# Edge sort of a four-layer graph network: 16-bit one-hots with the edge tile innermost, a paired prefix, and an earlier wait for the first dense products

### Which function is being tuned?

```python
edge_index = jnp.stack([src, dst])            # 50000 edges, dst sorted
# first layer, three times (l = 0, 1, 2):
hx = h @ lin_w[l]
msg = hx[row] * w[:, None] + ea               # row = src, w = dis[row] * dis[col]
out = jax.ops.segment_sum(msg, col, num_segments=n) + bias[l]
```

### Which lines change?

In the sort every one-hot is laid out with the edge tile as the innermost dimension, and the rank and the key are bf16 (the key of a block is made relative to the block once, ahead of the loop, `keys_b`; a repeated iota `iota_jt` is made once). POOL adds the one-hots of neighbouring tiles (`ohs_pair`), so that the prefix takes 9 products with ones (2025 columns) in place of 17 (3825 columns); TensorE waits for that sum (`s_pair`). The wait for the whole stage `scale` ahead of the first dense product is taken out; the wait of each unit for its own chunk of sources, which `dense` has already, remains.

```diff
@@ -157,11 +157,14 @@
         der_t = [cut(T0 + CW * 4 + 768 * k, FIELDS, 128) for k in range(len(TCH))]
         idx_i = cut(W0 + 3968, 3, TILES, dt=I32)
 
-        ohs = [cut(225 * k, JT, NB, dt=BF16) for k in range(2)]
-        vals = [cut(450 + 450 * k, JT, 2, NB, dt=BF16) for k in range(2)]
-        ohr = [cut(1350 + 1152 * k, JT, 128, dt=BF16) for k in range(2)]
+        ohs = [cut(225 * k, NB, JT, dt=BF16) for k in range(2)]
+        vals = [cut(450 + 450 * k, 2, NB, JT, dt=BF16) for k in range(2)]
+        ohr = [cut(1350 + 1152 * k, 128, JT, dt=BF16) for k in range(2)]
+        ohs_pair = [cut(W0 + 1088 + 1152 + 225 * k, NB, JT, dt=BF16) for k in range(2)]
         m32 = cut(3654, JT, NB)
-        rank = cut(4104, JT)
+        rank = cut(4104, JT, dt=BF16)
+        keys_b = cut(4880, NB, JT, dt=BF16)
+        iota_jt = cut(W0 + 1088, 128, JT, dt=BF16)
         filled = cut(4200, NB, NB)
         stage = [cut(4830 + 25 * k, 2 * NB, dt=BF16) for k in range(2)]
         slotr = cut(T0 + CW * 6, NB, 128, dt=BF16, parts=2 * NB)
@@ -201,13 +204,14 @@
             "chain_s", "mm_s", "flat_out", "flag_made", "passed"))
         norm_s, root_x, side_made, win_in = sem("norm_s"), sem("root_x"), sem("side_made"), sems("win_in", WGROUPS)
+        keyed = sem("keyed")
         kw_t, kw_c, der_s, der_c = sem("kw_t"), sem("kw_c"), sem("der_s"), sem("der_c")
         store, stored, full = sem("store"), sem("stored"), sem("full")
         pe_n, act_n, dve_n, pool_n = sem("pe_n"), sem("act_n"), sem("dve_n"), sem("pool_n")
         deg_turn, deg_row, deg_out, deg_back, acc1_in = sem("deg_turn"), sem("deg_row"), sem("deg_out"), sem("deg_back"), sems("acc1_in", CH)
 
...
-            "s_ohs", "s_pre", "s_mul", "s_rank", "s_ohr", "s_val", "s_slot", "s_col", "s_row", "s_rowc", "rows_out", "s_keep"))
+            "s_ohs", "s_pair", "s_pre", "s_mul", "s_rank", "s_ohr", "s_val", "s_slot", "s_col", "s_row", "s_rowc", "rows_out", "s_keep"))
         ea_in_s = sems("ea_in_s", 2)
             "e_oh", "e_z", "e_relu", "e_seg", "e_rows", "e_deg", "e_turn", "e_cols", "e_set"))
@@ -616,7 +620,7 @@
 
         @block.gpsimd
         def _(pool):
-            for q, n in ((pool_n, STEP0), (s_val, CRED), (s_keep, CRED), (e_deg, CRED)):
+            for q, n in ((pool_n, STEP0), (s_val, CRED), (s_pair, CRED), (s_keep, CRED), (e_deg, CRED)):
                 pool.sem_inc(q, n)
             pool.iota(iota_i, pattern=[[1, NP]], base=0, channel_multiplier=0).then_inc(consts, 1)
             pool.memset(ident[:, :], 0.0).then_inc(consts, 1)
@@ -634,10 +638,12 @@
 
             def make_values(b, par, nth, last):
                 pool.wait_ge(s_ohs, after(b))
+                pool.tensor_tensor(ohs_pair[par][:, :, 1:JT], ohs[par][:, :, 0:JT - 1], ohs[par][:, :, 1:JT], ALU.add)
+                pool.tensor_copy(ohs_pair[par][:, :, 0], ohs[par][:, :, 0]).then_inc(s_pair, 1)
                 pool.wait_ge(s_slot, after(b, back=2))
                 for k, f in ((0, SLO), (1, DLO)):
-                    ins = pool.tensor_tensor(vals[par][:, :, k, :], ohs[par],
-                                             kw[:, bass.ds(b * KW + f * JT, JT)].unsqueeze(2).to_broadcast([128, JT, NB]),
+                    ins = pool.tensor_tensor(vals[par][:, k, :, :], ohs[par],
+                                             kw[:, bass.ds(b * KW + f * JT, JT)].unsqueeze(1).to_broadcast([128, NB, JT]),
                                              ALU.mult)
                 ins.then_inc(s_val, 1)
                 if not is_first(b):
@@ -792,6 +798,7 @@
             link(dve.tensor_scalar(small[:, 2, :], small[:, 1, :], float(EP - WE), None, ALU.min))
             link(dve.tensor_copy(starts[:, :], small[0:1, 2, :]))
             assert links[0] == START_CHAIN
+            dve.tensor_copy(iota_jt, iota[:, 0:128].unsqueeze(2).to_broadcast([128, 128, JT])).then_inc(keyed, 1)
 
             def step(ph, name, ins):
                 tick("dve", ph, name, ins)
@@ -900,8 +907,7 @@
                 dve.wait_ge(s_val, after(b, back=2))
                 dve.wait_ge(s_mul, after(b, back=2))
                 dve.wait_ge(s_pre, after(b, back=2))
-                dve.tensor_tensor(ohs[par], iota[:, bass.ds(b * 32, NB)].unsqueeze(1).to_broadcast([128, JT, NB]),
-                                  kw[:, bass.ds(b * KW + KEY * JT, JT)].unsqueeze(2).to_broadcast([128, JT, NB]),
+                dve.tensor_tensor(ohs[par], iota_jt[:, 0:NB, :], keys_b[:, bass.ds(b, 1), :].to_broadcast([128, NB, JT]),
                                   ALU.is_equal).then_inc(s_ohs, 1)
 
             def column(b, par):
@@ -915,18 +921,23 @@
                 if not last:
                     buckets_of(b + 1, 1 - par)
                 dve.wait_ge(s_pre, after(b))
-                dve.tensor_tensor(m32, ohs[par], ps[:, 512 * par:512 * par + JT * NB].rearrange("p (j s) -> p j s", s=NB),
+                dve.tensor_tensor(m32.rearrange("p j s -> p s j"), ohs[par], ps[:, 512 * par:512 * par + JT * NB].rearrange("p (s j) -> p s j", j=JT),
                                   ALU.mult).then_inc(s_mul, 1)
                 dve.wait_ge(s_mul, after(b))
-                dve.tensor_reduce(rank, m32, AX.X, ALU.add).then_inc(s_rank, 1)
+                with nc.allow_low_precision(reason="one term of each sum is not zero, and ranks over 256 match nothing"):
+                    dve.tensor_reduce(rank, m32, AX.X, ALU.add).then_inc(s_rank, 1)
                 dve.wait_ge(s_rank, after(b))
                 dve.wait_ge(s_slot, after(b, back=2))
-                dve.tensor_tensor(ohr[par], iota[:, 0:128].unsqueeze(1).to_broadcast([128, JT, 128]),
-                                  rank.unsqueeze(2).to_broadcast([128, JT, 128]), ALU.is_equal).then_inc(s_ohr, 1)
+                dve.tensor_tensor(ohr[par], iota_jt, rank.unsqueeze(1).to_broadcast([128, 128, JT]),
+                                  ALU.is_equal).then_inc(s_ohr, 1)
                 if not is_first(b):
                     column(b - 1, 1 - par)
 
             dve.wait_ge(kw_c, 2 * WGROUPS)
+            block_key = iota[:, 0:32 * NB].rearrange("p (b k) -> p b k", k=32)[:, :, 0:1]
+            dve.tensor_tensor(keys_b, kw[:, :].rearrange("p (b f j) -> p b f j", f=FIELDS, j=JT)[:, :, KEY, :],
+                              block_key.to_broadcast([128, NB, JT]), ALU.subtract).then_inc(keyed, 1)
+            dve.wait_ge(keyed, 2)
             buckets_of(0, 0)
             over_blocks(dve, sort_block)
             column(NB - 1, 0)
@@ -1686,10 +1697,11 @@
                 at_ps = 512 * par
                 pe.wait_ge(s_ohs, after(b))
                 pe.wait_ge(s_mul, after(b, back=2))
-                flat_ones = ohs[par].rearrange("p j s -> p (j s)")
-                pe.matmul(ps[:, at_ps:at_ps + JT * NB], lower_b[:, :], flat_ones, start=True, stop=False, skip_group_check=True)
-                for d in range(1, JT):
-                    last = pe.matmul(ps[:, at_ps + d * NB:at_ps + JT * NB], ones_b[:, :], flat_ones[:, 0:(JT - d) * NB],
+                ranks = ps[:, at_ps:at_ps + JT * NB].rearrange("p (s j) -> p s j", j=JT)
+                pe.matmul(ranks, lower_b[:, :], ohs[par], start=True, stop=False, skip_group_check=True)
+                pe.wait_ge(s_pair, after(b))
+                for d in range(1, JT, 2):
+                    last = pe.matmul(ranks[:, :, d:JT], ones_b[:, :], ohs_pair[par][:, :, 0:JT - d],
                                      start=False, stop=(d == JT - 1), skip_group_check=True)
                 last.then_inc(s_pre, 1)
 
@@ -1699,8 +1711,8 @@
                 pe.wait_ge(s_val, after(b))
                 pe.wait_ge(s_col, after(b, back=2))
                 for j in range(JT):
-                    last = pe.matmul(ps[:, at_ps:at_ps + 2 * NB], ohr[par][:, j, :],
-                                     vals[par][:, j, :, :].rearrange("p a s -> p (a s)"), start=(j == 0), stop=(j == JT - 1))
+                    last = pe.matmul(ps[:, at_ps:at_ps + 2 * NB].rearrange("p (a s) -> p a s", a=2), ohr[par][:, :, j],
+                                     vals[par][:, :, :, j], start=(j == 0), stop=(j == JT - 1))
                 last.then_inc(s_slot, 1)
 
             def turn_rows(b, par):
@@ -1882,7 +1894,6 @@
                 ph = f"gcn{layer}"
                 with pe.If(unfitting == 0):
                     if layer == 0:
-                        phase_done(pe, "scale")
                         pe.wait_ge(a_ev, unit(NB - 1, CB - 1))
                         pe.wait_ge(e_cols, after(NB - 1))
                     gcn_phase(layer, True)
```

More of the change, by code:

```diff
@@ L207, in build @@
         deg_turn, deg_row, deg_out, deg_back, acc1_in = sem("deg_turn"), sem("deg_row"), sem("deg_out"), sem("deg_back"), sems("acc1_in", CH)
-        s_ohs, s_pre, s_mul, s_rank, s_ohr, s_val, s_slot, s_col, s_row, s_rowc, rows_out, s_keep = (sem(n) for n in (
-            "s_ohs", "s_pre", "s_mul", "s_rank", "s_ohr", "s_val", "s_slot", "s_col", "s_row", "s_rowc", "rows_out", "s_keep"))
```

(2 more changed lines are left out.)

### What does the profiler show before the change?

The page is one execution under the profiler, slowest core; times in us unless marked ns, Lnnn a source line. Parts: engine busy times, 40 slices in busy tenths (PEclk is TensorE's granted clock), DMA queues, the critical chain, the costliest instruction groups (busy, mean ns, idle before and its releaser), DMA issues. The chain is left out here.

```text
span 2410.4 us, 46480 instructions
## 1 busy us (share of the span) xinstructions
PE 2002.2 (83%) x16989; PEld 1386.6 (58%) x16989; DVE 1547.8 (64%) x3313; ACT 874.8 (36%) x1467; POOL 423.0 (18%) x326
## 2 busy tenths in 40 slices
PE   1677999999959999995888888767999986477797
PEld 1444555555525565664777777657889874233354
DVE  3896777666753434456677777546888865799701
ACT  2003555555531212234666666443322224211000
POOL 0441111111101122112555555410000000000000
PEclk6888999999979999998999999978999986699999
DMA  4000111111126565631332333102444420100063
GB/s 133 3 0 30 66 68 59 59 59 59 59 103 203 184 200 168 189 114 58 98 97 95 97 96 97 55 1 85 127 128 133 128 77 1 55 0 0 15 191 110
DMA packets 141493, 210.88 MB, mean 87 GB/s; under 512 B 10968, under 2 KB 94172, under 8 KB 140928
## 3 DMA queue, kind: packets, MB, share of 16 engines
q1 hardware_dynamic: 141313, 208.41, 27.1%
HBM read 179.49 MB, written 28.89 MB: 86 GB/s over the span
## 5 line engine op out<-in xcount | busy, mean ns | idle before, releaser
L1899 PE MATMUL ps<-area 128*128 128x128 bf16 x7500 | 475.7, 220 | 12.0 <-DVE area L1112 11.8
L1899 PEld LDWEIGHTS ps<-area 128*128 128x128 bf16 x7500 | 426.6, 98 | 54.5 <-issue 47.0
L1827 PE MATMUL ps<-area 128*128 128x512 bf16 (+1 forms) x3000 | 416.0, 301 | 35.6 <-DVEq L357 29.1
L1492 ACT ACTIVATE msg<-ps 128x512 fp32r<-128x512 f32 x471 | 277.9, 596 | 283.8 <-PE ps L1899 270.7
L1827 PEld LDWEIGHTS ps<-area 128*128 128x128 bf16 x3000 | 233.0, 98 | 213.8 <-ACTq L357 29.2
L1928 PE MATMUL ps<-msg,ohseg 128*128 128x512 f32 (+1 forms) x1250 | 294.1, 357 | 69.1 <-POOL msg L717 44.1
L1123 DVE SCALAR_TENSOR_TENSOR msg<-ps,msg 128x512 fp32r<-128x512 f32 x314 | 215.2, 685 | 181.1 <-ACT msg L1492 181.0
L1743 PE MATMUL ps<-area 128*128 128x385 f32 x900 | 327.7, 504 | 0.0
L717 POOL TENSOR_TENSOR msg<-area,msg 128x512 fp32r<-128x512 f32 (+1 forms) x157 | 228.7, 1457 | 226.3 <-ACT area L1498 223.3
L959 DVE TENSOR_TENSOR area<-iota_b,slotc 128x640 bf16<-128x640 bf16 x250 | 190.7, 820 | 117.2 <-PE ps L1752 117.1
L1743 PEld LDWEIGHTS ps<-area 128*128 128x128 f32 x900 | 161.7, 190 | 156.6 <-issue 64.0
(11 more groups left out here) (185 smaller groups left out, 1884.7 us busy)
## 6 DMA issues: line engine op xcount, KB each, us to landing
area<-a_d SPq DMA_DIRECT2D x100, 800.0 KB, 4.4
area<-rows_sage SPq DMA_DIRECT2D x156, 256.0 KB, 3.2
area<-rows_mlp SPq DMA_DIRECT2D x156, 256.0 KB, 3.2
a_d<-area SPq DMA_DIRECT2D x25, 800.0 KB, 3.4
e_d<-area SPq DMA_DIRECT2D x25, 192.0 KB, 3.4
acc<-e_d SPq DMA_DIRECT2D x15, 320.0 KB, 4.8
area<-ea_in SPq DMA_DIRECT2D x50, 42.5 KB
area<-ea_in SPq DMA_DIRECT2D x50, 34.0 KB
```

Source lines behind the costliest of these rows:

```text
L1492: act.activation(msg[u % 3][:, 0:n, k, :], z_bank(u, n).rearrange("p (q f) -> p q f", f=D), func)\
L1827: last = pe.matmul(ps[:, at_ps + k:at_ps + k + width], parts[:, q * CB + s, part, :], ring[r][:, s, k:k + width], start=(q == 0 and s == 0 ...
L1899: last = pe.matmul(z_bank(u)[:, 128 * j:128 * j + 128], ohT[u % 3][:, j, side_of, :], parts(b, s)[:, part, :], start=(opens and part == 0 ...
```

### How long did it take before?

| what | value |
|---|---|
| median of 3 runs | 2409.72 us |
| the profiled execution: its time, its span | 2412.18 us, 2410.4 us |
| PE, DVE, ACT, POOL busy (share of the span) | 83%, 64%, 36%, 18% |
| sort of 25 blocks, stretch 62 to 188 us | 126 us, 5.0 us for a block |
| busy in that stretch: DVE, PE, POOL, ACT | 120.0, 86.0, 55.7, 6.2 us |
| granted clock of TensorE in that stretch (1 is 2.4 GHz) | 0.83; it changes between 1.2 and 2.4 GHz |
| the 17 products with ones of a block, at 2.4 GHz | 1.80 us for 3825 columns |
| stage `scale`: first DVE operation, last DVE operation ends | 691.0 us, 714.2 us |
| eviction of the first finished dense chunk (ACT L1299) begins | 736.8 us |

### Faster or slower?

Slower: a run takes 1.2% more time than it did.

The changed kernel takes 2438.48 us (median of four runs, 2436.97 to 2440.67) where the kernel before takes 2410.91 us in the same comparison: a ratio of 1.0117, 95% interval 1.0099 to 1.0134. It is 27.6 us slower.

What follows compares the result with a forecast made beforehand. VectorE bounds the sort before; the change closes a ring through POOL, TensorE and VectorE. 2409.7 + 32 (25 sort blocks) + 1 (keys) - 18 (dense products) = 2424 us, range 2404 to 2439.

Steps and rivals of the forecast that it cites:

- the ring in the sort: Sort block: POOL, TensorE and VectorE wait on each other in turn; 5.6 to 6.45 us, likeliest 6.3, against 5.0.
- the multiplication and the reduction of the ranks: Sort block, on VectorE between the products with ones and the rank one-hot: 1.3 us, taken from the profile before.
- VectorE's rank one-hot: Sort block, L924: 2304 elements at the bf16 rate of L1112, 0.51 ns each, about 1.2 us instead of 3.07.
- VectorE's work in a block: Sort: all of VectorE's work in one block falls from 5.2 to about 3.1 us.
- The nine products with ones: Sort block, TensorE: 2025 of 3825 columns, 0.95 us at 2.4 GHz, 1.8 at 1.2 GHz.
- the sum at the lower clock: Sort block: all terms once round, with the nine products at 1.2 GHz; 6.45 us, upper end of 5.6 to 6.45.
- keeping a column: Sort block, POOL: keeping the column of block b-1 before the pair sums of block b+1, 0.45 us.
- the pair sum, its edge copy and the handovers: Sort block: POOL's pair sum about 0.9 us (half of L639's 1.83), edge copy 0.2, handovers 0.2.
- the other two terms: Sort block: VectorE's column with its handover to POOL 0.35 us, and the rank one-hot 1.25 us.
- The lower clock: Sort, TensorE: mostly 1.2 GHz expected, since TensorE falls to under half busy.
- The dense products: After the sort: units follow the scaling, last ends near 718.5 instead of 736.7, 18 us less, nothing later taking it back.
- The strongest way to the other side: Sort: POOL's bf16 pair sum at half the charge, TensorE at full clock; block 5.1 us, kernel about 2395 us.

### Why was the prediction right and where it failed?

The prediction said slower, with 2424 us and a range of 2404 to 2439; the kernel takes 2438.5 us. The direction and the mechanism held, the size did not: it forecast 14 us of loss, and 27.6 were measured, about twice as much. The step that failed is the price of the ring in the sort, above all the multiplication and the reduction of the ranks, priced at 1.3 us and measured at 1.83.

The main cause of the slowdown is the pair sum on POOL, put where the change puts it. POOL adds the pairs of a block only after it has kept the column that VectorE makes after the previous block's rank one-hot, and TensorE and VectorE cannot go on to the ranks without the pairs. A loop in which VectorE was busy 107 of 110 us, at 4.94 us for a block, became a ring of POOL, TensorE and VectorE, each of which waits for the one ahead, at 6.90 us. With the pair sums and their wait taken out of the changed kernel, and 17 products in place of 9, it took 2370.9 us, 67.6 us less. With the same pair sums issued by POOL one block ahead it took 2385.9 us, 52.5 us less: most of the cost is the place, not the work. There POOL, busy 97 of 110 us, and not the ring sets the block of 4.68 us.

The parts of the change can be put on one after the other. The earlier dense products, alone on the kernel before, gave 17.5 us (2393.7 against 2411.1). The 16-bit layout on top of them, without pair sums, gave another 22.8 us (2370.9 against 2393.7). The pair sums then took 67.6 us. That these add up to the whole change (+27.3, measured +27.6) is no test, since each step starts where the one before ends; it says only what each part is worth in this order, and no run has the pair sums without the layout.

Point by point:

- VectorE's rank one-hot was to fall from 3.07 to about 1.2 us in the 16-bit form: it took 1.36 us. The rate came from another operation with bf16 on both sides, and it was near enough. The Trainium skill, page "VectorE: DVE Perf Modes", section "What auto-detection actually checks", says that an operation with two sources takes two elements in a cycle if every tensor is 16-bit with step one; the trace agrees: 2304 elements took 1.36 us, and the same number in f32 takes 2.56 us in the edge stage. The 3.07 us were not all the operation's own: in the kernel before, the same one-hot took 2.56 us in the two blocks in which POOL was not multiplying values as it began, and 3.06 to 3.27 us in the 23 others.
- The ring was forecast at 5.6 to 6.45 us, likeliest 6.3; once round takes 7.01 us, and with the short first block the mean is 6.90. This is the step that failed, the size of terms on the ring. The multiplication and reduction of the ranks were carried over from the kernel before at 1.3 us, and take 1.83 us from the start of the one to the start of the one-hot behind them: the new layout turns the write of the masked ranks, with 25 f32 from one element to the next, and the multiplication takes 1.09 us in place of 0.61. Written in order it took 0.62 us again, and the reduction, now reading with a step, 0.99. An operation whose shape and type did not change was priced as unchanged although its access pattern had. In the main for the same reason VectorE's work in a block, forecast at 3.1 us, adds up to 3.65.
- The nine products with ones were priced at 1.8 us at 1.2 GHz, by scaling the time of 17 products with their columns (twice the 0.95 us given for 2.4 GHz is 1.9, so the sum was a little low); they took 2.06 us, 2.09 to the start of the multiplication. With TensorE kept at 2.4 GHz by idle products they took 1.20 us. The difference, 0.86 us, is that of the columns (2025 at 1.2 and at 2.4 GHz are 1.69 and 0.84 us); by this estimate about 0.36 us does not go with the clock. The likeliest ring of 6.3 us also lies 0.15 us under the sum at the lower clock, and no block had the full one.
- Working the other way, keeping a column took 0.26 us and not 0.45, and the pair sum, its edge copy and the handovers 1.18 and not 1.3. From 6.45 us, the sum at the lower clock: +0.53 for the ranks, +0.29 for the nine products, -0.19 and -0.12, and +0.04 in the other two terms are 7.0 us. So the smaller errors hid 0.3 us of the two large ones, by luck. Between 6.3 and 6.90 lie 0.6 us, over 25 blocks 15 us, and 2424 + 15 is the measured time.
- The lower clock was forecast and came: 0.50 in the sort, against 0.84 before. The reason given for it, TensorE under half busy, is not what the profile shows: it was busy 70 of 110 us, at the lower clock. It stands still for 2.4 us on the mean in every block before the pairs arrive. Keeping it at work took 17.6 us off, so the clock is about a quarter of the 67.6 us; the rest is the ring and the added work on POOL.
- The dense products were to gain 18 us, and nothing later to take it back: 17.5 us, measured alone.
- The strongest way to the other side, a POOL pair sum at half the price and a full clock, did not come: the pair sum took 0.89 us (0.9 charged).

With the pair sums moved ahead, POOL's value products take 1.54 us on the mean in place of 1.01. The traces show what stretches them: they now meet VectorE's rank one-hot. The first of the two products of a block, which begins before the one-hot, takes 1.01 us as ever; the second, which is issued while the one-hot runs, takes about 2.1 us; and in the first block, where nothing overlaps, each takes 1.00 us. The Trainium skill, page "GPSIMD Engine Reference", section "Key points", says that POOL shares its SBUF interfaces with VectorE and contends with VectorE instructions that have two SBUF inputs. The traces agree, with these numbers.

### What carries over to other kernels?

Before work is moved to an engine that is half idle, follow the order in which that engine issues its work: here 1.2 us of additions in each of 25 blocks cost 67.6 us of the kernel, because they were placed behind an operation that waited for the end of the previous block, and 52.5 us of that came back by placing them one block earlier. Fewer columns on TensorE are worth nothing where they leave it waiting: 17 products at 2.4 GHz took as long as 9 at 1.2. When a layout is turned for one operation, price again every operation that reads or writes it, by its step, and move the step where it costs least.

### What did the runs show of the hardware that was not expected?

- VectorE's one-hot and a POOL product, all of whose operands are in SBUF, held each other up: whichever began second took longer, by about what was left of the first. Rows of the kernel before, with no value product on POOL as the one-hot begins, and with 0.66 us of one left:

```profile
72.05 2.56 DVE L924 TENSOR_TENSOR area<-iota,area 128x2304 bf16<-128x2304 f32 x1
...
76.48 3.07 DVE L924 TENSOR_TENSOR area<-iota,area 128x2304 bf16<-128x2304 f32 x1
```

  With 0.66 us left the one-hot took 0.51 us more, with 0.86 us left 0.71 more. In the first block of the changed kernel, with 1.00 us left, the bf16 one took 2.21 us in place of 1.36. With the pair sums moved ahead it was POOL's second product that took 2.1 us in place of 1.0. VectorE's multiplication that reads PSUM took no longer beside a value product (1.10 us) than alone (1.09).
- A step in f32 costs VectorE on either side: 450 elements took 0.61 us with contiguous operands, 1.09 us when written with a step of 25 elements (100 bytes), and a reduction of the same elements 0.62 us contiguous and 0.99 us read with a step of 18 (72 bytes). The Trainium skill, page "SBUF — State Buffer", says in its note on cachelines that accesses which move to a new 16-byte line pay a penalty; the traces agree in kind, with these numbers.
- TensorE's products of one-hot and values take longer with the edge tile innermost, where both are read with a step of 18 bf16: a load of the one-hot as weights lasts 143 ns (median of 450) against 96 ns when packed, and the 18 products of a block 1.88 to 1.91 us against 0.63 us at 2.4 GHz and 0.93 at 1.2 before. They took that long with the clock at 0.50 and at 0.94 alike, so the array's clock does not bind them; whether the loads do, or the reading of the values, no run separates.
- In the kernel without pair sums those 18 products are nearly half of TensorE's 4 us in a block, so the turned layout, which serves VectorE, makes TensorE the busiest engine (96.9 of the 98 us from 66 to 164 us).
